# Holding back three weight loads until gather 25 has landed, with four accumulating gathers instead of eight

## The chip, the cores and the metric

The kernel runs on the 8 cores of one Trainium2 chip. All cores run the same program, each on its own 256 rows of the batch; they do not exchange data. The metric is the device time of the slowest core, in microseconds (us). TensorE (PE) multiplies, VectorE (DVE) and ScalarE (ACT) work on tensors, GpSimd (POOL) issues the gathers and SyncE (SP) the plain loads. Each engine executes its own instructions strictly in the order in which they are written; semaphores order them across engines.

## The reference: what is computed

A small network on sparse inputs, in float32:

```
w = clip(onehot(white_indices) @ ft_w.T, -1, 1)      # 2048 x 512, 30 features of 4476 active in a row
b = clip(onehot(black_indices) @ ft_w.T, -1, 1)
h = relu(concat([w, b]) @ w1.T + b1)                 # 512
h = relu(h @ w2.T + b2)                              # 256
h = relu(h @ w3.T + b3)                              # 128
out = h @ wo.T + bo                                  # 2048
```

The one-hot matrix has ones at the listed features; a feature listed twice in a row counts once.

## The kernel before, in words

A core has 256 rows on two sides (white, black), that is four blocks of 128. Three of them are computed on PE and the fourth, `GATHERED_BLOCK`, by gathers.

**The three blocks on PE.** DVE compares indices with tables and makes one-hot tensors (`high_hot`, `low_hot`, L357) in 24 groups, eight to a block. PE multiplies them (`count`, L503), and ACT takes the sign of the counts, which gives the 0/1 matrix `multihot` (L450). The weights are 43 tiles of 128 x 512: 35 for the features, 8 for layer 1. They are loaded by SP in pairs (two tiles, 512 KB) into `stage`, a ring of 8 pairs (L266). Every pair is split in two float32r parts: `high_part`, made by ACT (L460; pair 4 by DVE, L366), and `low_part` = stage - high_part, made by DVE (`make_low`, L249). These parts stand in rings of 6 pairs. PE multiplies every feature tile by three blocks, high part and low part (L508). For tiles 0 to 11 it does all high parts first, then all low parts; from tile 12 (pair 6) on it goes tile by tile. The last five tiles (30 to 34) are multiplied block by block (`end_tiles`), so that block 0 can be clipped (`clip`, DVE L406), turned by four transposes on PE (`turn`, L585), and read back while the others end. Then follows layer 1 (L609, tiles 35 to 42, pairs 17 to 21), layer 2 (L639, L648) and the small rest.

**The gathered block.** POOL issues 30 indirect DMAs (`gather`, L287), one for each of the 30 features; each fetches 128 rows of 2 KB. They go into ten slots of `sums`: two kept ones (gathers 0, 1) and four pairs of slots. In the kernel before, gathers 2 to 9 fill the four pairs of slots, gathers 10 to 17 accumulate onto them (the DMA adds to what is there), and gathers 18 to 29 fill them again. DVE adds a pair of slots to the kept pair (`add_slots`, L386), called a slot add here, and numbered from 0; there are ten. A gather that fills a slot again waits for the slot add that has emptied it. `GATHERED_BEHIND` holds gathers 2 to 9 behind DVE's one-hot groups (a wait on `onehots_ready`).

**What sets the order.** Everything is written out by hand in tables. `ADDED_BEFORE` says ahead of which `make_low(pair)` DVE does a slot add; since DVE goes in order, an add that waits for its gathers holds up all lows behind it. `HIGH_BEFORE` and `HIGH_AFTER` place the high parts of pairs 0 to 5 among ACT's groups and DVE's one-hots. `EARLY_PAIRS` (21 before) is the number of pairs whose parts are made ahead of the clips. SP's load of pair p waits for `low_made` of pair p - 8.

Of the kernel before, what the change touches and what calls it, by code (L numbers as in the profile page):

```python
# [14 lines left out]
HIGHS = -(-FEATURES // TILE)  # L15
# [10 lines left out]
KEPT = 2  # L26
SLOTS = 8


GATHER_PLAN = [(slot, False) for slot in range(KEPT + SLOTS)]  # L30
GATHER_PLAN += [(KEPT + slot, True) for slot in range(SLOTS)]
GATHER_PLAN += [(KEPT + number % SLOTS, False) for number in range(ACTIVE - len(GATHER_PLAN))]
assert len(GATHER_PLAN) == ACTIVE

# [38 lines left out]
RING = 12  # L73
PAIR = 2
PAIRS = -(-TILES // PAIR)
FIRST_PAIRS = RING // PAIR
LAST_TILES = 5

EARLY_PAIRS = (HIGHS - LAST_TILES + RING) // PAIR

HIGH_BEFORE = {4: 0, 6: 1, 9: 2, 13: 3, 20: 5}

HIGH_AFTER = {18: 4}

ADDED_BEFORE = {8: 1, 10: 1, 12: 1, 14: 1, 16: 1, 17: 1, 19: 1, 20: 1}

FIRST_ORDER, SECOND_ORDER, THIRD_ORDER = [*range(8)], [8, 9], [10, 11]

# [5 lines left out]

MARKED_FIRST = 12

GATHERED_BEHIND = {2: 4, 3: 8, 4: 10, 5: 14, 6: 16, 7: 18, 8: 22, 9: 24}

MARKED_AFTER = 14

# [3 lines left out]
def nnue_kernel(nc, indices, code_table, gather_indices, unit_matrix, weight_tiles, feature_rows, w2, w3,  # L106
# [4 lines left out]
    with ExitStack() as ctx:  # L111
# [121 lines left out]
        def wait_low(engine, tile):  # L233
            engine.wait_ge(low_made, tile // PAIR + 1)
# [19 lines left out]
        @block.sync  # L254
        def _(sp):
            sp.dma_start(listed[:, :], gather_indices).then_inc(listed_loaded, 16)
            sp.dma_start(index[:, :], indices).then_inc(index_loaded, 16)
            sp.dma_start(low_codes, code_table[:, COUNTS:COUNTS + TILE, :]).then_inc(low_codes_loaded, 16)
            first = 0
            for c, size in enumerate(CHUNKS):  # L260
                if first >= STAGE_RING:

                    for tile in range(first - STAGE_RING, first + size - STAGE_RING, PAIR):
                        wait_low(sp, tile)
                slot = first % STAGE_RING
                sp.dma_start(stage[:, slot:slot + size, :], weight_tiles[:, first:first + size, :])\  # L266
                    .then_inc(chunk_loaded[c], 16)
                first += size
                if first == STAGE_RING:
                    sp.dma_start(identity[:, :], unit_matrix).then_inc(constants_loaded, 16)  # L270
                    sp.dma_start(bias[:, :], biases).then_inc(constants_loaded, 16)
                    sp.dma_start(bias_out[:, :], bo).then_inc(constants_loaded, 16)

            last_slot = GATHER_PLAN[-1][0]
            sp.wait_ge(gathered[last_slot], 16 * sum(slot == last_slot for slot, _ in GATHER_PLAN))
            sp.dma_start(w2_sb[:, :, :], w2).then_inc(last_weights_loaded, 16)
            sp.dma_start(w3_sb[:, :, :], w3).then_inc(last_weights_loaded, 16)
            sp.wait_ge(layer_read, H1 // TILE + 3 * HALVES)
            sp.dma_start(out, scores[:, :]).then_inc(stored, 16)
            sp.wait_ge(stored, 16)  # L280

        @block.gpsimd
        def _(pool):
# [15 lines left out]
            pool.wait_ge(row_steps, 4)  # L299
            for number in range(1, ACTIVE):  # L300
                if number in GATHERED_BEHIND:
                    pool.wait_ge(onehots_ready, GATHERED_BEHIND[number])
                slot, again = GATHER_PLAN[number]
                if number == MARKED_FIRST:
                    pool.wait_ge(row_steps, 8)
                before = sum(slot == other for other, _ in GATHER_PLAN[:number])
                if again:
                    pool.wait_ge(gathered[slot], 16 * before)
                elif before:

                    filled = [fill for fill, (first, _, at) in enumerate(FILLS)
                              if first - (first - KEPT) % 2 == slot - (slot - KEPT) % 2 and at < number - number % 2]
                    pool.wait_ge(slots_added, filled[-1] + 1)
                gather(number, rows_wanted)

        @block.vector
        def _(dve):
# [84 lines left out]
            def clip(i):  # L402
                dve.wait_ge(transform_done, i + 1)
                if i >= 2:
                    dve.wait_ge(block_turned, i - 1)
                nc.vector.tensor_scalar(clipped[i % 2][:, :], transform[:, TURN_ORDER[i], :], 1.0, -1.0,  # L406
                                        ALU.min, ALU.max).then_inc(transform_clipped, 1)


            clip(0)  # L410
            clip(1)
            for fill in range(added, len(FILLS)):
                add_slots(fill)
            make_hidden0_low(0)
            make_hidden0_low(1)
            for pair in range(EARLY_PAIRS, PAIRS):
                make_low(pair)
            clip(2)
            dve.wait_ge(slots_added, len(FILLS))
            nc.vector.tensor_tensor(sums[:, 0, :], sums[:, 0, :], sums[:, 1, :], ALU.add).then_inc(slots_added, 1)  # L420
            dve.wait_ge(slots_added, len(FILLS) + 1)
            nc.vector.tensor_scalar(sums[:, 0, :], sums[:, 0, :], 1.0, -1.0, ALU.min, ALU.max).then_inc(sums_clipped, 1)
            make_hidden0_low(2)
            make_hidden0_low(3)

            dve.wait_ge(last_weights_loaded, 32)
            nc.vector.tensor_copy(w2_high, w2_sb[:, :, :]).then_inc(w2_parts_made, 1)
# [291 lines left out]
```

## Time and profile before

| | |
|---|---|
| runs | 102.83 us median of 3 (102.32 to 103.03) |
| profiled execution | 101.41 us |
| its span, slowest core (4) | 99.7 us |
| spans of the other cores | 94.7 to 99.3 us |
| busy on core 4 | PE 90.0, DVE 67.0, POOL 48.0, ACT 42.7 us |
| DMA | 20.28 MB, of it 12.18 MB by SP's queue and 7.87 MB by the gathers |

The profile is of one execution. The span of a core runs from its first to its last instruction; the execution's time is 1.7 us more than the span of its slowest core. The views used below are the list of cores, the timeline of an engine (start, duration, engine, line, operation, and in brackets how long the engine had been idle and what released it; the end of the last of several rows' matmuls is modelled), the chain of waits that ended last, the table of windows, and the DMA queues in a window.

### The profile page before, as it was taken

What the parts mean: (1) busy time and instruction counts of PE and PEld (TensorE: products, weight loads), DVE (VectorE), ACT (ScalarE), POOL (GpSimd) and SP (SyncE); (2) the same over time, 40 slices, a digit from 0 to 9 for tenths busy, and PEclk for the clock granted to TensorE, in tenths of its full rate; (3) what the DMA queues carried; (4) which work ended last, traced back from release to release, by engine and by line L of the source; (5) the groups of instructions that cost most, each with busy time, mean ns of one, the idle gap of its engine ahead of it and who ended that gap; (6) DMA issues with size and microseconds to landing.
All of it is one profiled execution on the core that took longest, in us unless ns stands there. A gap on an engine that the chain in (4) does not pass through costs nothing.

```text
span 99.7 us, 1312 instructions; the slowest of 8 cores (94.7 to 99.7 us)
## 1 busy us (share of the span) xinstructions
PE 90.0 (90%) x475; PEld 70.7 (71%) x475; DVE 67.0 (67%) x91; ACT 42.7 (43%) x61; POOL 48.0 (48%) x37
## 2 busy tenths in 40 slices
PE   4998959999989999999999999997509999999982
PEld 1355737667568888888888888884308899999970
DVE  0599999986996063493908576959999861563720
ACT  3126998875960178833334444440002402204342
POOL 7734997884688888787430708265600000000000
PEclk9999995799999999999999999999965599999999
DMA  1899999998678999999999999995437000000000
GB/s 45 149 306 286 309 322 327 310 341 268 155 270 222 279 270 289 295 300 286 288 303 296 349 275 317 293 326 173 118 94 245 25 0 0 0 0 0 0 0 7
DMA packets 7216, 20.28 MB, mean 203 GB/s; under 512 B 1336, under 2 KB 1833, under 8 KB 7209
## 3 DMA queue, kind: packets, MB, share of 16 engines
q1 hardware_dynamic: 4162, 12.18, 38.7%
q0 software_dynamic: 2912, 7.87, 30.2%
q10 hardware_dynamic: 135, 0.13, 0.4%
q8 instruction: 4, 0.07, 0.2%
q14 instruction: 3, 0.02, 0.1%
HBM read 20.18 MB, written 0.00 MB: 202 GB/s over the span
## 4 chain that ended last, share of the span: by engine, by line
DMA 34%; PE 22%; DVE 18%; issue 11%; POOL 10%; ACT 1%; ACTq 0%; DVEq 0%; POOLq 0%
DMA sums<-feature_rows_dram,rows_wanted 34%; PE banks L609 11%; POOL sums L287 8%; DVE high_hot L357 5%; DVE low_hot L357 4%; PE banks L508 4%; DVE sums L386 4%; DVE low_part L249 3%; PE banks L585 3%; PE banks L648 2%; POOL later L295 1%; PE banks L639 1%; PE banks L658 1%; POOL later L293 1%; DVE clipped L406 1%
## 5 line engine op out<-in xcount | busy, mean ns | idle before, releaser
L287 POOL DMA_INDIRECT sums<-feature_rows_dram,rows_wanted x29 | 44.3, 1526 | 22.2 <-DVE sums L386 11.3
L508 PE MATMUL banks<-high_part,multihot 128*128 128x512 f32 x105 | 36.0, 429 | 1.0 <-ACT multihot L450 1.0
L460 ACT ACTIVATE high_part<-stage 128x1024 fp32r<-128x1024 f32 (+1 forms) x21 | 21.9, 1042 | 21.9 <-PE banks L508 21.9
L508 PE MATMUL banks<-low_part,multihot 128*128 128x512 f32 x105 | 30.4, 399 | 0.6 <-DVE low_part L249 0.6
L249 DVE TENSOR_TENSOR low_part<-stage,high_part 128x1024 fp32r<-128x1024 f32 (+1 forms) x22 | 25.5, 1194 | 4.3 <-ACT high_part L460 4.1
L508 PEld LDWEIGHTS banks<-high_part,multihot 128*128 128x128 f32 x105 | 20.9, 201 | 5.9 <-ACT multihot L450 1.7
L508 PEld LDWEIGHTS banks<-low_part,multihot 128*128 128x128 f32 x105 | 20.3, 194 | 5.2 <-DVE low_part L249 1.0
L386 DVE TENSOR_TENSOR sums<-sums 128x1024 f32<-128x1024 f32 x10 | 12.2, 1223 | 11.4 <-DMA sums<-feature_rows_dram,rows_wanted 11.4
L450 ACT ACTIVATE multihot<-banks 128x560 fp32r<-128x560 f32 x24 | 14.5, 645 | 7.5 <-PE banks L503 7.0
L503 PE MATMUL banks<-high_hot,low_hot 120*128 120x140 f16 x96 | 16.4, 306 | 0.9 <-issue 0.3
L503 PEld LDWEIGHTS banks<-high_hot,low_hot 120*128 120x128 f16 x96 | 9.3, 121 | 6.5 <-issue 3.8
L357 DVE TENSOR_TENSOR high_hot<-codes,high 120x1120 f16<-120x1120 f16 (+1 forms) x13 | 9.0, 690 | 1.3 <-PE banks L503 0.9
L478 ACT ACTIVATE hidden_high<-banks 128x512 fp32r<-128x512 f32 x4 | 2.4, 599 | 16.5 <-PE banks L585 16.5
L526 PE MATMUL banks<-zeros 128*128 128x512 f16 x21 | 7.9, 485 | 1.4 <-POOL zeros L292 1.4
L609 PE MATMUL banks<-hidden_high,high_part 128*128 128x256 f32 x32 | 8.6, 287 | 0.0
L609 PE MATMUL banks<-hidden_high,low_part 128*128 128x256 f32 x32 | 8.4, 280 | 0.0
L357 DVE TENSOR_TENSOR low_hot<-codes,low 120x1024 f16<-120x1024 f16 (+1 forms) x13 | 8.3, 638 | 0.0
L609 PE MATMUL banks<-hidden_low,high_part 128*128 128x256 f32 x32 | 7.1, 281 | 0.0
L489 ACT ACTIVATE stage<-banks,bias 128x256 f32<-128x256 f32 (+1 forms) x8 | 3.2, 419 | 7.8 <-PE banks L609 5.1
L609 PEld LDWEIGHTS banks<-hidden_high,low_part 128*128 128x128 f32 x32 | 6.0, 189 | 0.0
L609 PEld LDWEIGHTS banks<-hidden_high,high_part 128*128 128x128 f32 x32 | 6.0, 188 | 0.0
L585 PE MATMUL banks<-identity,clipped 128*128 128x128 f32 x12 | 2.8, 375 | 3.5 <-DVE clipped L406 3.5
(41 smaller groups left out, 44.4 us busy)
## 6 DMA issues: line engine op xcount, KB each, us to landing
stage<-weight_tiles_dram SPq DMA_DIRECT2D x21, 512.0 KB, 9.7
w_sb<-w_dram SPq DMA_DIRECT2D x1, 512.0 KB, 3.9
sums<-feature_rows_dram,rows_wanted POOLq DMA_INDIRECT x29, 10.6
stage<-weight_tiles_dram SPq DMA_DIRECT2D x1, 256.0 KB
codes<-codes_dram ACTq DMA_DIRECT2D x1, 131.2 KB, 2.4
w_sb<-w_dram SPq DMA_DIRECT2D x1, 128.0 KB, 3.9
codes<-codes_dram SPq DMA_DIRECT2D x1, 120.0 KB
identity<-identity_dram SPq DMA_DIRECT2D x1, 64.0 KB
```

Source lines behind the costliest of these rows:

```text
L249: return engine.tensor_tensor(low_part[:, in_ring(pair, RING), :], stage[:, in_ring(pair, STAGE_RING), :], high_part[:, in_ring(pair, RING ...
L287: nc.gpsimd.indirect_dma_start(out=sums[:, slot, :], out_offset=None, in_=feature_rows, in_offset=bass.IndirectOffsetOnAxis(ap=rows[:, num ...
L357: last = nc.vector.tensor_tensor(hot[:, slots, :, :], table.unsqueeze(1).to_broadcast(shape), wanted[:, quads].rearrange("p (g q) -> p g q ...
L386: nc.vector.tensor_tensor(sums[:, 0:KEPT, :], sums[:, 0:KEPT, :], sums[:, slot:slot + 2, :], ALU.add).then_inc(slots_added, 1)
L450: nc.scalar.activation(multihot[:, :, g * GROUP_COLUMNS:(g + 1) * GROUP_COLUMNS].rearrange("p h (q b) -> p h q b", b=QUAD), count_ring[:, ...
L460: nc.scalar.activation(high_part[:, in_ring(pair, RING), :], stage[:, in_ring(pair, STAGE_RING), :], ACT.Copy).then_inc(high_made, 1)
L489: nc.scalar.activation(to, source, ACT.Relu, bias=bias[:, column:column + 1]).then_inc(layer_read, 1)
L503: last = nc.tensor.matmul(count_ring[:, g % COUNT_RING, q, 0:COUNTS], low_hot[:, g % HOT_RING, :, q], high_hot[:, g % HOT_RING, :, q], sta ...
L508: return nc.tensor.matmul(transform[:, b, :], multihot[:, tile, b * TILE:(b + 1) * TILE], part[:, tile % RING, :], start=tile == FIRST_ORD ...
L526: nc.tensor.matmul(transform[:, 0, :], zeros[:, 0:TILE], zeros[:, :], start=True, stop=True)
L585: last = nc.tensor.transpose(turned[i % 2][:, m * TILE:(m + 1) * TILE], source[:, m * TILE:(m + 1) * TILE], identity[:, :])
L609: last = nc.tensor.matmul(layer1[:, t, 0:ROWS], part[:, tile % RING, t * TILE:(t + 1) * TILE], hidden[:, side, m, :], stop=final, start=si ...
```

## The change

Five things are changed together.

1. **Loads.** SP's load of pair 19 (and so those of 20 and 21 behind it) waits until gather 25 has landed.
2. **DVE behind the clips.** `EARLY_PAIRS` is 19: the parts of pairs 19 and 20 are made after the clips, on ACT after the second read-back, on DVE after the last slot adds and the clip of the gathered sums.
3. **Gathers.** Only gathers 10 to 13 accumulate (on slots 6 to 9, so on gathers 6 to 9); 14 to 29 fill slots. There are twelve slot adds, ten ahead of the clips at new places: ahead of pairs 0, 1, 6, 8, 10, 12, 13, 15, 16 and 18. Add 0 takes gathers 0 to 3, add 1 takes 4 and 5, add 2 takes 6, 7, 10, 11, add 3 takes 8, 9, 12, 13, and adds 4 to 11 take 14, 15 and so on to 28, 29.
4. **High part of pair 1** is made by DVE after ten one-hot groups, not by ACT.
5. **Gathers 2 to 9** wait for ACT's groups (`multihot_ready`: 2, 5, 7, 10, 12, 15, 18, 21), not for DVE's one-hots.

```
-GATHER_PLAN += [(KEPT + slot, True) for slot in range(SLOTS)]
+GATHER_PLAN += [(KEPT + slot, True) for slot in range(SLOTS // 2, SLOTS)]
...
-EARLY_PAIRS = (HIGHS - LAST_TILES + RING) // PAIR
+EARLY_PAIRS = (HIGHS - LAST_TILES + RING) // PAIR - 2
+GATHERED_FIRST = 25
-HIGH_BEFORE = {4: 0, 6: 1, 9: 2, 13: 3, 20: 5}
-HIGH_AFTER = {18: 4}
-ADDED_BEFORE = {8: 1, 10: 1, 12: 1, 14: 1, 16: 1, 17: 1, 19: 1, 20: 1}
+HIGH_BEFORE = {4: 0, 9: 2, 13: 3, 20: 5}
+HIGH_AFTER = {10: 1, 18: 4}
+ADDED_BEFORE = {0: 1, 1: 1, 6: 1, 8: 1, 10: 1, 12: 1, 13: 1, 15: 1, 16: 1, 18: 1}
...
-GATHERED_BEHIND = {2: 4, 3: 8, 4: 10, 5: 14, 6: 16, 7: 18, 8: 22, 9: 24}
+GATHERED_BEHIND = {2: 2, 3: 5, 4: 7, 5: 10, 6: 12, 7: 15, 8: 18, 9: 21}
...
+                if first == PAIR * EARLY_PAIRS:
+                    slot = GATHER_PLAN[GATHERED_FIRST][0]
+                    sp.wait_ge(gathered[slot], 16 * sum(slot == other for other, _ in GATHER_PLAN[:GATHERED_FIRST + 1]))
...
-                    pool.wait_ge(onehots_ready, GATHERED_BEHIND[number])
+                    pool.wait_ge(multihot_ready, GATHERED_BEHIND[number])
...
             clip(0)
             clip(1)
+            make_hidden0_low(0)
+            make_hidden0_low(1)
+            clip(2)
             for fill in range(added, len(FILLS)):
                 add_slots(fill)
-            make_hidden0_low(0)
-            make_hidden0_low(1)
-            for pair in range(EARLY_PAIRS, PAIRS):
-                make_low(pair)
-            clip(2)
...
+            make_low(EARLY_PAIRS)
+            make_low(EARLY_PAIRS + 1)
             make_hidden0_low(2)
             make_hidden0_low(3)
+            for pair in range(EARLY_PAIRS + 2, PAIRS):
+                make_low(pair)
```

Below, `gathered2` to `gathered9` are the semaphores of the slots, `high_made` counts ACT's high parts, and the number of a `chunk` is that of its pair. DVE behind its last one-hots, before:

```order
L357 TENSOR_TENSOR low_hot<-codes,low 120x1024
L249 TENSOR_TENSOR low_part<-stage,high_part 128x1024 [waits chunk0_loaded,high_made]
L249 TENSOR_TENSOR low_part<-stage,high_part 128x1024 [waits chunk1_loaded,high_made]
L249 TENSOR_TENSOR low_part<-stage,high_part 128x1024 [waits chunk2_loaded,high_made]
L249 TENSOR_TENSOR low_part<-stage,high_part 128x1024 [waits chunk3_loaded,high_made]
L249 TENSOR_TENSOR low_part<-stage,high_part 128x1024 [waits chunk4_loaded,high_made_dve]
L249 TENSOR_TENSOR low_part<-stage,high_part 128x1024 [waits chunk5_loaded,high_made]
L249 TENSOR_TENSOR low_part<-stage,high_part 128x1024 [waits chunk6_loaded,high_made]
L249 TENSOR_TENSOR low_part<-stage,high_part 128x1024 [waits chunk7_loaded,high_made]
L386 TENSOR_TENSOR sums<-sums 128x1024 [waits gathered2,gathered3,gathered1,gathered0]
L249 TENSOR_TENSOR low_part<-stage,high_part 128x1024 [waits chunk8_loaded,high_made]
```

and in the change:

```order
L362 TENSOR_TENSOR low_hot<-codes,low 120x1024
L391 TENSOR_TENSOR sums<-sums 128x1024 [waits gathered2,gathered3,gathered1,gathered0]
L251 TENSOR_TENSOR low_part<-stage,high_part 128x1024 [waits chunk0_loaded,high_made]
L391 TENSOR_TENSOR sums<-sums 128x1024 [waits gathered5,gathered4,slots_added]
L251 TENSOR_TENSOR low_part<-stage,high_part 128x1024 [waits chunk1_loaded,high_made_dve]
L251 TENSOR_TENSOR low_part<-stage,high_part 128x1024 [waits chunk2_loaded,high_made]
L251 TENSOR_TENSOR low_part<-stage,high_part 128x1024 [waits chunk3_loaded,high_made]
L251 TENSOR_TENSOR low_part<-stage,high_part 128x1024 [waits chunk4_loaded,high_made_dve]
L251 TENSOR_TENSOR low_part<-stage,high_part 128x1024 [waits chunk5_loaded,high_made]
L391 TENSOR_TENSOR sums<-sums 128x1024 [waits gathered7,gathered6,slots_added]
L251 TENSOR_TENSOR low_part<-stage,high_part 128x1024 [waits chunk6_loaded,high_made]
```

Before, no slot add stood ahead of the lows of pairs 0 to 7; now adds 0 and 1 stand ahead of pairs 0 and 1, and add 2, which needs gathers 10 and 11, ahead of pair 6. DVE from its last early lows to the clips, before:

```order
L249 TENSOR_TENSOR low_part<-stage,high_part 128x1024 [waits chunk17_loaded,high_made]
L249 TENSOR_TENSOR low_part<-stage,high_part 128x1024 [waits chunk18_loaded,high_made]
L386 TENSOR_TENSOR sums<-sums 128x1024 [waits gathered7,gathered6,slots_added]
L249 TENSOR_TENSOR low_part<-stage,high_part 128x1024 [waits chunk19_loaded,high_made]
L386 TENSOR_TENSOR sums<-sums 128x1024 [waits gathered9,gathered8,slots_added]
L249 TENSOR_TENSOR low_part<-stage,high_part 128x1024 [waits chunk20_loaded,high_made]
L406 TENSOR_SCALAR clipped<-banks 128x512 [waits transform_done] x2
```

and in the change, up to the parts behind the clips:

```order
L251 TENSOR_TENSOR low_part<-stage,high_part 128x1024 [waits chunk17_loaded,high_made]
L391 TENSOR_TENSOR sums<-sums 128x1024 [waits gathered5,gathered4,slots_added]
L251 TENSOR_TENSOR low_part<-stage,high_part 128x1024 [waits chunk18_loaded,high_made]
L411 TENSOR_SCALAR clipped<-banks 128x512 [waits transform_done] x2
L404 TENSOR_TENSOR hidden_low<-banks,hidden_high 128x4x128 [waits hidden0_high_made] x2
L411 TENSOR_SCALAR clipped<-banks 128x512 [waits block_turned,transform_done]
L391 TENSOR_TENSOR sums<-sums 128x1024 [waits gathered7,gathered6,slots_added]
L391 TENSOR_TENSOR sums<-sums 128x1024 [waits gathered9,gathered8,slots_added]
L423 TENSOR_TENSOR sums<-sums 128x512 [waits slots_added]
L425 TENSOR_SCALAR sums<-sums 128x512 [waits slots_added]
L251 TENSOR_TENSOR low_part<-stage,high_part 128x1024 [waits chunk19_loaded,high_made]
L251 TENSOR_TENSOR low_part<-stage,high_part 128x1024 [waits chunk20_loaded,high_made]
```

The lows of pairs 19 and 20 and two slot adds that stood ahead of the clips are gone from there; one add stands between the lows of pairs 17 and 18.

## Rows read from the trace of the kernel before

**Rows 1.** All cores: span and mean granted TensorE clock.

```profile
core 0: 95.4 us, clock 0.982
...
core 4: 99.7 us, clock 0.949
...
core 6: 94.7 us, clock 0.982
core 7: 99.3 us, clock 0.981
```

**Rows 2.** Chain of waits that ended last, core 4: start us, us, what.

```profile
49.97 15.91 DMA sums<-feature_rows_dram,rows_wanted
...
69.42 1.22 DVE sums L386
...
73.96 0.69 DVE clipped L406
```

**Rows 3.** Timeline of PE, core 4: start us, us, engine, line, operation.

```profile
14.32 0.49 PE L508 MATMUL banks<-high_part,multihot 128*128 128x512 f32 x1 [1.04 <-ACT multihot L450]
...
28.09 5.05 PE L508 MATMUL banks<-high_part,multihot 128*128 128x512 f32 x20
32.97 8.32 PE L508 MATMUL banks<-low_part,multihot 128*128 128x512 f32 x36
...
41.81 0.84 PE L508 MATMUL banks<-low_part,multihot 128*128 128x512 f32 x3
...
68.42 0.50 PE L508 MATMUL banks<-low_part,multihot 128*128 128x512 f32 x1 [0.61 <-DVE low_part L249]
...
70.81 0.39 PE L508 MATMUL banks<-low_part,multihot 128*128 128x512 f32 x1
74.70 1.11 PE L585 MATMUL banks<-identity,clipped 128*128 128x128 f32 x4 [3.49 <-DVE clipped L406]
```

**Rows 4.** Timeline of DVE, core 4.

```profile
24.67 6.89 DVE L249 TENSOR_TENSOR low_part<-stage,high_part 128x1024 fp32r<-128x1024 f32 x6
...
41.36 1.23 DVE L386 TENSOR_TENSOR sums<-sums 128x1024 f32<-128x1024 f32 x1 [3.10 <-DMA sums<-feature_rows_dram,rows_wanted]
...
46.49 1.22 DVE L386 TENSOR_TENSOR sums<-sums 128x1024 f32<-128x1024 f32 x1 [1.63 <-DMA sums<-feature_rows_dram,rows_wanted]
...
66.00 1.23 DVE L386 TENSOR_TENSOR sums<-sums 128x1024 f32<-128x1024 f32 x1 [1.42 <-DMA sums<-feature_rows_dram,rows_wanted]
67.14 2.36 DVE L249 TENSOR_TENSOR low_part<-stage,high_part 128x1024 fp32r<-128x1024 f32 x2
```

**Rows 5.** Windows of core 4: each engine's busy us, then PEclk, DMA share, GB/s.

```profile
15.00:18.50 3.50, 3.50 (x19) 2.46 (x17) 3.40 (x8) 2.62 (x5) 2.89 (x3) 0.52 0.98 322
75.00:80.00 5.00, 5.00 (x17) 4.12 (x16) 4.44 (x6) 1.72 (x3) 0.00 (x0) 0.50 0.42 134
```

**Rows 6.** Timeline of DVE, core 6: the second clip.

```profile
71.91 0.69 DVE L406 TENSOR_SCALAR clipped<-banks 128x512 f32<-128x512 f32 x1 [0.46 <-PE banks L508]
```

**Rows 7.** Timeline of POOL, core 4: gathers 2, 9, 10, 11.

```profile
8.89 6.95 POOL L287 DMA_INDIRECT sums<-feature_rows_dram,rows_wanted  x1 [2.59 <-DVE low_hot L357]
...
25.52 1.18 POOL L287 DMA_INDIRECT sums<-feature_rows_dram,rows_wanted  x1 [1.33 <-issue]
27.01 2.60 POOL L287 DMA_INDIRECT sums<-feature_rows_dram,rows_wanted  x1 [0.30 <-issue]
29.91 1.93 POOL L287 DMA_INDIRECT sums<-feature_rows_dram,rows_wanted  x1 [0.31 <-issue]
```

**Rows 8.** Timeline of ACT, core 4: the last four groups.

```profile
26.89 2.23 ACT L450 ACTIVATE multihot<-banks 128x560 fp32r<-128x560 f32 x4
```

**Rows 9.** DMA packets and gather queue, core 4, 42 to 52 us.

```profile
DMA packets 1071, 2.94 MB, mean 294 GB/s; under 512 B 120, under 2 KB 120, under 8 KB 1069
...
q0 software_dynamic: 536, 0.98, 53.7%
```

**Rows 10.** Gather queue, core 4, 64 to 68 us.

```profile
q0 software_dynamic: 322, 1.04, 79.8%
```

## The prediction

> **What bounds the kernel now.** The list of cores comes first [rows 1]: spans of 94.7 to 99.7 us, and the core that sets the time, core 4, has a granted clock of 0.949 where the quickest, core 6, has 0.982. So the same program loses time on PE to waits and to the clock in some cores and not in others, and one must ask where. The page has PE busy 90% of core 4's span, so what matters are its few waits.
>
> The timeline of PE [rows 3] shows them: 1.04 us at 14.32 for ACT's groups, 0.61 us at 68.42 for the low part of pair 17, and 3.49 us ahead of the first transposes at 74.70, for the clip. The clip does not wait for PE: block 0 ended before 71 (PE's last product of blocks 0 and 1 begins at 70.81 and ends at 71.2). The chain of waits [rows 2] says what held the clip: 15.91 us of gathers in flight up to 65.88, then DVE's slot adds at 69.42 and later, then the clip at 73.96. DVE goes in order, and it was held at 66.00 by a wait of 1.42 us for gathers [rows 4]; behind that stood lows 17, 18, an add, low 19, an add and low 20, eight us of work ahead of the clips. After that wait PE's clock fell: in 75 to 80 us it is granted 0.50 of full speed, 1.2 GHz where it has 2.4 GHz elsewhere [rows 5].
>
> What both cost together can be read from core 6, which is spared: there the second clip starts at 71.91, 0.46 us after DVE had run dry, released by PE [rows 6]. From that instant (blocks 0 and 1 done) to the end of the span are 94.7 - 71.9 = 22.8 us on core 6; on core 4 it is 99.7 - 71.2 = 28.5 us. So **the wait at the clips and the slow clock behind it cost core 4 5.7 us**.
>
> **The change part by part** (core 4 throughout).
>
> *Behind the clips.* In the change DVE has behind low 17 one add (9), low 18 and the clips; lows 19 and 20 and two adds are gone from ahead of them, 4 x 1.2 = 4.9 us. Also all adds come relatively earlier, and four fewer gathers accumulate. That last is worth much: from 42 to 52 us the gather queue moved 0.98 MB, 3.7 gathers of 0.262 MB, with 53.7% of the engines, so 1.43 us of all engines for each accumulating one; from 64 to 68 us it moved 1.04 MB with 79.8%, 0.80 us for each plain one [rows 9, 10]. Four times 0.63 are 2.5 us of transfer less, and a queue that shares the engines with weight loads (2.7 us a gather in rows 9) gains twice that. I expect the last gathers well before 70, DVE idle when block 0 ends, and so **-5.7 us** (bounds: 0 if DVE is as late as before, -5.7). The wait for low 17 goes with it, **-0.6**.
>
> *What the parts behind the clips cost.* From the end of block 1 (time T) I count with rows of before: the second turn waits for the clip (as on core 6, included in 22.8); clip 2 ends at T+3.8; two adds, the last sum and its clip end at T+7.3; low 19 at T+8.4, low 20 at T+9.6, the third and fourth `hidden0_low` at T+10.9. PE reaches tile 38 (pair 19) at T+8.1 and wants its low part at T+8.3, and the second side's `hidden0_low` at T+10.7. Both are short waits, **+0.35** in sum (bounds 0 and 1.5). ACT's high parts of 19 to 21 (2.7 us) lie between T+2 and T+5, ahead of the turn at T+6, at nothing while the loads have landed.
>
> *The held loads*, 1.31 MB, take 4.5 us at 294 GB/s [rows 9] from gather 25 on. Gather 25 should land by 63, the loads by 69, and they are wanted at T+2, beyond 73. At nothing; without that cover each us of lateness is a us on the path.
>
> *The start.* ACT loses one high part ahead of block 0's last groups, so the 1.04 us wait at 14.32 goes; DVE gains a cast of 0.7 us, and without its waits for PE still ends its one-hots at about 24.0 instead of 24.67. PE then follows DVE instead of trailing it by 3 us and begins the 20 high products at about 25.9 instead of 28.09. These take 4.9 us, and from 32.97 to tile 12's low part at 41.81 are 8.8 [rows 3]. So PE wants low 6 at 39.6, 2.2 us earlier than before.
>
> *But low 6 now stands behind add 2*, which needs gather 11. Before, gather 11 was issued by 31.84 [rows 7] and DVE's first add, which waited for it, went at 41.36 [rows 4]: 9.5 us from issue to landing. Now gather 9 waits for the 21st group; before that was 27.45 (the first of four from 26.89, [rows 8]), now I take 26.0, since ACT and PE are 1 to 2 us ahead; gather 9 before went at 25.52, so gathers 10 and 11 go 0.8 us later. Against that the loads of pairs 8 to 13, which share the engines, come 1.6 us later, since adds 0 and 1 (2 x 1.15) delay the lows that release them. I take gather 11 at 41.0, near the row of 41.36 (bounds: 38.5, if it lands 6.3 us behind an issue at 32.2; 43.6, if the gate opens at 27.5). Add 2 (1.15) and low 6 (1.22) behind it: 43.4. **+1.6 us** against 41.81 (bounds -2.2, where PE is the limit, to +4.2).
>
> *The clock.* PE would then stand for 3.8 us (39.6 to 43.4). The wait of 3.49 at the clips was followed by the lower clock, and so was the one of 1.04 at 14.32, for some 3.5 us at 0.52 [rows 5]; that loses half of it. **+1.7** (bounds 0, and 3.4 for twice that stretch).
>
> *Later adds.* Add 3, ahead of pair 8, needs gather 13, which came 5.1 us behind gather 11 before (41.36 to 46.49, [rows 4]): 46.1, so low 8 at 48.5, wanted at 43.4 + 5.5 = 48.9. Just covered. Adds 4 to 9 have two pairs of PE time (2.7 us each) for gathers of 1.5 us each: nothing.
>
> Sum: -5.7 - 0.6 + 0.35 + 1.6 + 1.7 = -2.65. The profiled execution of 101.41 becomes 98.8; the runs' median stands 1.4 above it, so the time is 102.83 - 2.65 = **100.2 us**. The gathers' late landing is thus the term that decides.
>
> The issue of gather 2 took 6.95 us while DVE compared without a pause; gathers 10 and 11, issued under DVE's subtractions, took 2.60 and 1.93 [rows 7]. The Trainium skill (SBUF — State Buffer, "SBUF: two separate sides") says that GpSimd and VectorE share a port pair by an exclusive lock, and that VectorE operations with two SBUF inputs can hold it. By that rule the trace's long issues agree, and adds 0 and 1, such operations, lengthen DVE's busy stretch over gathers 11 and 12.
>
> **The rivals.**
>
> *Gathers in time.* With weight loads 1.6 us later and the queue free, gathers 10 to 13 land some 2 us sooner (gather 11 at 39): low 6 at 41.4 to 42, and no lower clock behind the shorter wait, as core 6 was spared one at the clips. Then +0.1 - 5.7 - 0.6 + 0.35 = -5.85, **97.0 us**. For it: half of DMA's time is gathers. Against it: gathers are issued one behind the other and later than before.
>
> *Given back.* Low 6 at 44.5 and the slow clock for twice the stretch, +2.7 + 3.4 - 5.95 = +0.15, **103.0 us**. For it: core 4 had it that way at the clips; the time is that of the slowest of eight cores.
>
> *Adds on the path, slower than before.* Add 2 ahead of low 6 and add 3 ahead of low 8 both hold PE. It decides once gather 11 lands later than 43.2: then low 6 comes at 45.6 and gather 13, at 48.3 or more, holds low 8 too: +4.2 + 3.4 - 5.95 = +1.65, **104.5 us**. For it: 9.5 us from issue to landing, and slack of 0.4 us at pair 8. Against it: fewer bytes in flight.
>
> *Long issues.* By lengths of [rows 7], gather 11's issue under two adds takes 2.60 instead of 1.93; low 6 comes 0.7 later: **100.9 us**. The skill's rule above is what would make it so; the sum's 41.0 has the row's length in it.
>
> *The change does not take the wait away.* If gathers 24 and 25 land later than 70, add 9 holds the clips and the loads come late. I see no row for it: gather 25 is freed by add 5, ahead of pair 12. It is counted with the adds on the path.
>
> **How the numbers follow.** Forecast 0.42, gathers in time 0.20, given back 0.18, adds on the path 0.15, long issues 0.05. The forecast's own range is 98.7 to 101.9 (clock 0 to 3.4, gather 11 within 1.5 us). The 8-in-10 range leaves out the outer half of the slower case and the outer part of the faster one: 96.6 to 103.8. A measurement of this kernel tells 1% from no change. Faster by over 1% (under 101.8): 0.20 + 0.40 + 0.03 = 0.63; within 1%: 0.20; slower: 0.17.
>
> **What would show it.** PE: no wait at 14; a wait ahead of tile 12's low part that DVE's low part ends, at 43 to 44, with a lower clock in the slices behind; transposes within 1 us of block 1's end on all cores; short waits in layer 1. DVE: the third slot add begins as a gather lands, at 41. POOL: last gather landed before 70. SP: load of pair 19 at about 60 to 63. I am wrong if add 2 finds its gathers landed (then faster), or if PE waits at the clips again or for pair 8 (then slower).

## The result: slower, where faster was forecast

The changed kernel takes 102.75 us (median of 20 runs, 101.38 to 103.95); the kernel before, run beside it, 102.27 us (20 runs, 99.88 to 103.09). The ratio is **1.018 (95% interval 1.009 to 1.027): slower**. It compares only executions in which neither half of the chip was disturbed, which is why it is not the quotient of the medians (1.005). How much slower is not settled: the same two kernels once more (e1 below) gave 1.011 (1.004 to 1.017), so the first interval leaves 2% open and the second lies below it. What both exclude is the forecast, 100.2 us, 2.6% faster.

The list of cores after, to be read beside [rows 1]:

```profile
core 0: 98.1 us, clock 0.965
core 1: 96.4 us, clock 0.982
...
core 4: 97.2 us, clock 0.982
core 5: 100.7 us, clock 0.966
core 6: 98.9 us, clock 0.983
core 7: 100.8 us, clock 0.966
```

Before, the slowest core had 99.7 us and the quickest 94.7. Now both ends are later, and the late ones stand together: cores 0 to 3 have 96.4 to 98.1 us, three of cores 4 to 7 have 98.9 to 100.8. So two things must be explained: what all cores have, and what the second group has besides.

The page of core 7, the parts on its engines and on PE's clock:

```profile
PE 89.8 (89%) x475; PEld 70.6 (70%) x475; DVE 69.8 (69%) x94; ACT 41.7 (41%) x60; POOL 50.4 (50%) x37
...
PE   4999999799489999901999999999999999999982
...
DVE  0599999999999200009999996799103689995720
...
PEclk9999999999859999999599999999999999999999
```

A slice is 2.5 us. DVE is idle (0) in four slices on end, 35 to 45 us, and PE (0 and 1) in two, 43 to 48; the clock falls twice, at 25 to 30 and at 48 to 50. From there to the end nothing is left of the wait at the clips that bound the kernel before.

The waits of core 7, in us: total, how many, longest:

```profile
DVE sums L391 <- DMA sums<-feature_rows_dram,rows_wanted: 13.1, 3, 11.8
...
POOL sums L292 <- ACT multihot L457: 8.1, 4, 4.4
...
PE banks L515 <- DVE low_part L251: 4.5, 1, 4.5
```

The three belong together. Read in order of time, on core 7, first ACT, whose groups release the gathers (start us, us, operation, and in brackets how long the engine had stood and what ended it):

```profile
22.95 0.64 ACT L457 ACTIVATE multihot<-banks 128x560 fp32r<-128x560 f32 x1 [0.46 <-PE banks L510]
25.94 0.64 ACT L457 ACTIVATE multihot<-banks 128x560 fp32r<-128x560 f32 x1 [2.35 <-PE banks L510]
26.48 1.05 ACT L467 ACTIVATE high_part<-stage 128x1024 fp32r<-128x1024 f32 x1
27.42 2.21 ACT L457 ACTIVATE multihot<-banks 128x560 fp32r<-128x560 f32 x4
```

ACT stands for 2.35 us ahead of its 20th group (there are 24; four follow the high part). The row names PE, but PE had long been done. Counted back from its last group in the same way, the products that this group needs begin at 22.89 and end at 23.58, so ACT had its input ready for those 2.35 us; PE itself stood later, until ACT had taken a group:

```profile
22.89 0.69 PE L510 MATMUL banks<-high_hot,low_hot 120*128 120x140 f16 x4
...
26.73 0.67 PE L510 MATMUL banks<-high_hot,low_hot 120*128 120x140 f16 x4 [1.41 <-ACT multihot L457]
```

The 21st group, on which gather 9 now waits, is the first of the four from 27.42. POOL's gathers 9, 10 and 11 on core 7:

```profile
28.82 2.02 POOL L292 DMA_INDIRECT sums<-feature_rows_dram,rows_wanted  x1 [4.40 <-ACT multihot L457]
31.11 2.65 POOL L292 DMA_INDIRECT sums<-feature_rows_dram,rows_wanted  x1 [0.27 <-issue]
34.03 1.56 POOL L292 DMA_INDIRECT sums<-feature_rows_dram,rows_wanted  x1 [0.27 <-issue]
```

The 21st group ends at 28.0. Gather 9 goes 3.3 us later than in [rows 7], and gather 11's issue ends at 35.59 instead of 31.84. Then DVE's add 2, and PE's first product with the low part of pair 6 (tile 12):

```profile
45.18 1.23 DVE L391 TENSOR_TENSOR sums<-sums 128x1024 f32<-128x1024 f32 x1 [11.75 <-DMA sums<-feature_rows_dram,rows_wanted]
```

```profile
47.59 0.80 PE L515 MATMUL banks<-low_part,multihot 128*128 128x512 f32 x1 [4.51 <-DVE low_part L251]
```

In [rows 3] tile 12's low part came at 41.81, and no wait stood before it. The two windows behind (as in [rows 5]) show the lower clock after this wait, and when it is back:

```profile
47.60:50.50 2.90, 2.90 (x7) 2.32 (x8) 2.90 (x3) 0.00 (x0) 2.63 (x2) 0.50 0.78 206
50.50:54.00 3.50, 3.50 (x16) 2.85 (x15) 3.50 (x4) 1.06 (x1) 2.96 (x3) 0.94 1.00 309
```

Core 0 has the same chain without the stall. Its ACT went from group to group with 0.35 us between, and its gathers 9 and 11 and add 2 are:

```profile
26.22 1.93 POOL L292 DMA_INDIRECT sums<-feature_rows_dram,rows_wanted  x1 [2.07 <-ACT multihot L457]
...
31.38 1.93 POOL L292 DMA_INDIRECT sums<-feature_rows_dram,rows_wanted  x1 [0.30 <-issue]
```

```profile
41.75 1.23 DVE L391 TENSOR_TENSOR sums<-sums 128x1024 f32<-128x1024 f32 x1 [8.74 <-DMA sums<-feature_rows_dram,rows_wanted]
```

At the other end the change did what it says. DVE and PE of core 7 at the clips:

```profile
75.53 0.69 DVE L411 TENSOR_SCALAR clipped<-banks 128x512 f32<-128x512 f32 x1 [4.69 <-PE banks L515]
77.80 0.69 DVE L411 TENSOR_SCALAR clipped<-banks 128x512 f32<-128x512 f32 x1 [1.58 <-PE banks L515]
```

```profile
77.60 0.60 PE L592 MATMUL banks<-identity,clipped 128*128 128x128 f32 x4
...
86.55 0.39 PE L616 MATMUL banks<-hidden_high,low_part 128*128 128x256 f32 x1 [0.24 <-DVE low_part L251]
```

DVE now waits for PE, not PE for the clip: the transposes follow the last product of block 1 at once, where [rows 3] had 3.49 us of waiting. The one wait in layer 1 is 0.24 us, for low 19.

### The profile page after: what moved, and what is told of

Its sections match the earlier page's. It is cut to its first block, busy times and chain, and to the rows that moved or that the text cites. A ratio compares the mean times of both kernels' runs of the same rounds, so it can differ in the third digit from the quotient of the medians.

```text
span 100.8 us, 1317 instructions; the slowest of 8 cores (96.4 to 100.8 us)
## 1 busy us (share of the span) xinstructions
PE 89.8 (89%) x475; PEld 70.6 (70%) x475; DVE 69.8 (69%) x94; ACT 41.7 (41%) x60; POOL 50.4 (50%) x37
## 3 DMA queue, kind: packets, MB, share of 16 engines
q0 software_dynamic: 2656, 7.87, 26.6%
## 4 chain that ended last, share of the span: by engine, by line
PE 52%; DVE 19%; DMA 14%; issue 6%; POOL 3%; ACT 3%; SPq 0%; ACTq 0%; DVEq 0%; POOLq 0%
PE banks L515 34%; DMA sums<-feature_rows_dram,rows_wanted 11%; PE banks L616 7%; DVE high_hot L362 5%; PE banks L510 5%; DVE low_hot L362 5%; DMA index<-indices_dram 3%; POOL sums L292 3%; DVE sums L391 3%; DVE low_part L251 2%; PE banks L655 2%; ACT multihot L457 1%; PE banks L592 1%; PE banks L646 1%; ACT high_part L467 1%
## 5 line engine op out<-in xcount | busy, mean ns | idle before, releaser
L292 POOL DMA_INDIRECT sums<-feature_rows_dram,rows_wanted x29 | 46.6, 1607 | 17.6 <-ACT multihot L457 8.1
L515 PE MATMUL banks<-high_part,multihot 128*128 128x512 f32 x105 | 35.4, 426 | 0.1
L467 ACT ACTIVATE high_part<-stage 128x1024 fp32r<-128x1024 f32 (+1 forms) x20 | 20.5, 1036 | 25.5 <-PE banks L515 23.9
L391 DVE TENSOR_TENSOR sums<-sums 128x1024 f32<-128x1024 f32 x12 | 14.7, 1222 | 13.3 <-DMA sums<-feature_rows_dram,rows_wanted 13.1
L533 PE MATMUL banks<-zeros 128*128 128x512 f16 x21 | 8.7, 530 | 1.4 <-POOL zeros L297 1.4
L411 DVE TENSOR_SCALAR clipped<-banks 128x512 f32<-128x512 f32 x3 | 2.1, 692 | 6.8 <-PE banks L515 6.8
```

Source lines behind the costliest of these rows:

```text
L292: nc.gpsimd.indirect_dma_start(out=sums[:, slot, :], out_offset=None, in_=feature_rows, in_offset=bass.IndirectOffsetOnAxis(ap=rows[:, num ...
L391: nc.vector.tensor_tensor(sums[:, 0:KEPT, :], sums[:, 0:KEPT, :], sums[:, slot:slot + 2, :], ALU.add).then_inc(slots_added, 1)
L467: nc.scalar.activation(high_part[:, in_ring(pair, RING), :], stage[:, in_ring(pair, STAGE_RING), :], ACT.Copy).then_inc(high_made, 1)
L515: return nc.tensor.matmul(transform[:, b, :], multihot[:, tile, b * TILE:(b + 1) * TILE], part[:, tile % RING, :], start=tile == FIRST_ORD ...
L533: nc.tensor.matmul(transform[:, 0, :], zeros[:, 0:TILE], zeros[:, :], start=True, stop=True)
```

## The experiments

Two theories stood. **A**: gather 9's gate, now on ACT's groups, opens late, and the add ahead of pair 6 passes that on to PE. **B**: the part behind the clips (held loads, lows 19 and 20 late) costs what it saves. All runs are of the whole computation. Beside each group of experiments the kernel before was run again: median 102.53 us for the first four, 101.48 for e5 to e8, 101.91 for e9 to e12. All of them ran on one chip.

**e1, the changed kernel again.** No edit.

> The changed kernel as it is, beside its variants on the same chip. Every theory: about 1.018 of the kernel before. The second slot-add wait (add 2, ahead of pair 6) holds TensorE 3 to 4.5 us at tile 12 on all cores, gather 9 is issued at 26 on cores 0 to 3 and at 28 to 29 on cores 4 to 7.

Measured: 103.44 us, ratio 1.011 (1.004 to 1.017). Here the other group is late: cores 0 to 3 have 99.0 to 101.2 us and gather 9 at 28.2 to 29.0, cores 4 to 7 have 96.9 to 98.9 us and gather 9 at 26.2 to 26.7. ACT's longest idle times at 22 to 26 us are 1.7 to 2.4 us on cores 0 to 3 and 0.35 on cores 4 to 7. The wait at tile 12 is there on both: 2.8 to 4.5 us on cores 0 to 3, 3.9 to 5.4 on cores 4 to 7, where PE came to it earlier. Core 3 shows one thing more:

```profile
28.78 5.26 POOL L292 DMA_INDIRECT sums<-feature_rows_dram,rows_wanted  x1 [4.42 <-ACT multihot L457]
```

A late gather 9 falls under DVE's five subtractions (27.46 to 33.2 on this core), and its issue took 5.26 us; on core 1 it was 5.33. These are the two slowest cores. On core 0, under the same subtractions, it took 1.12.

**e2, the gates as before.**

```
-GATHERED_BEHIND = {2: 2, 3: 5, 4: 7, 5: 10, 6: 12, 7: 15, 8: 18, 9: 21}
+GATHERED_BEHIND = {2: 4, 3: 8, 4: 10, 5: 14, 6: 16, 7: 18, 8: 22, 9: 24}
...
-pool.wait_ge(multihot_ready, GATHERED_BEHIND[number])
+pool.wait_ge(onehots_ready, GATHERED_BEHIND[number])
```

> Only the gates of gathers 2 to 9 are as before (on VectorE's one-hot groups). Theory A (gathers issued late because their gate hangs on ScalarE's groups, add 2 on the path): gather 9 is issued at about 24.5 on every core instead of 26.2 to 28.8, gather 11 lands 1.5 to 3 us sooner, TensorE's wait at tile 12 shrinks to 1 to 2.5 us, and the slowest core gains 2 to 3 us: 0.985 to 1.0 of before. Rival B (the parts made behind the clips and the held loads cost the time): no change against the changed kernel, 1.018. Rival C (the two further slot adds load VectorE): no change, 1.018.

Measured: 98.98 us, **0.967 (0.961 to 0.972)**, more than expected. Gather 9 goes at 25.0 to 25.7 on all eight cores, add 2 at 39.7 to 41.3, and the late group is gone: spans 95.4 to 97.3. Gather 9 of core 7, then add 2 of core 3, a stalled core, and of core 7:

```profile
25.02 2.00 POOL L292 DMA_INDIRECT sums<-feature_rows_dram,rows_wanted  x1 [0.27 <-issue]
```

```profile
39.67 1.23 DVE L391 TENSOR_TENSOR sums<-sums 128x1024 f32<-128x1024 f32 x1 [6.26 <-DMA sums<-feature_rows_dram,rows_wanted]
```

```profile
41.00 1.23 DVE L391 TENSOR_TENSOR sums<-sums 128x1024 f32<-128x1024 f32 x1 [7.99 <-DMA sums<-feature_rows_dram,rows_wanted]
```

POOL does not wait at all (0.27 us is its own gap between issues). Against the same cores of e1, add 2 comes 5.9 us earlier on core 3 (45.57 there) and 2.2 us earlier on core 7 (43.20). ACT still stalls, on cores 1 and 3 for over 3 us, but no gate hangs on it: on these two PE itself is late and does not wait at tile 12, while the other six still wait there for 2.1 to 3.5 us. B falls: the tail is whole here, and the kernel is 3.3% faster than before.

**e3, add 2 later.** The gates of the change; add 2 ahead of pair 8, add 3 ahead of pair 10, and so on.

```
-ADDED_BEFORE = {0: 1, 1: 1, 6: 1, 8: 1, 10: 1, 12: 1, 13: 1, 15: 1, 16: 1, 18: 1}
+ADDED_BEFORE = {0: 1, 1: 1, 8: 1, 10: 1, 11: 1, 12: 1, 13: 1, 15: 1, 16: 1, 18: 1}
```

> Only the places of adds 2 to 4 differ: ahead of pairs 8, 10 and 11 instead of 6, 8 and 10, the gates stay on ScalarE's groups. Theory A: the wait at tile 12 goes (3.4 to 4.5 us and the lower clock behind it, 1.7 us); the rest stays, so 4 to 6 us less than the changed kernel, 0.96 to 0.975 of before, unless add 2 now holds pair 8 instead. Rival B and C: 1.01 to 1.018. Rival D (the gathers are then freed later, and the clips wait again): TensorE's wait ahead of the first transposes comes back, about 1.0.

Measured: 98.72 us, **0.959 (0.951 to 0.967)**. The gathers are as late as in e1 (gather 9 at 28.6 to 28.8 on cores 1 to 3), but the add that needs them no longer stands ahead of the low part of pair 6. PE's waits ahead of low parts that are left are of 1.7 us at most; the first of core 7:

```profile
46.60 0.96 PE L515 MATMUL banks<-low_part,multihot 128*128 128x512 f32 x3 [1.01 <-DVE low_part L251]
```

Behind waits of this size PE kept its clock (1.000 on six cores, 0.982 on two). So it takes both, the later gate and the earlier add, to do the harm: with add 2 later the late gather 9 costs little, and with gather 9 earlier the early add 2 does.

**e4, both.** e2 and e3 together.

> Both edits: gates on VectorE's one-hots, adds 2 to 4 ahead of pairs 8, 10 and 11. Theory A: no wait at tile 12 or 16 on any core, 0.95 to 0.97 of before. Rival B and C: no better than 1.01.

Measured: 98.36 us, 0.955 (0.948 to 0.963), not to be told from e3. Six cores have 91.5 to 94.1 us at full clock; cores 1 and 3, on which ACT stalls, 96.9 and 96.0. Here the stall hurts in another way. ACT on core 1:

```profile
25.52 0.64 ACT L457 ACTIVATE multihot<-banks 128x560 fp32r<-128x560 f32 x1 [2.63 <-PE banks L510]
27.05 0.64 ACT L457 ACTIVATE multihot<-banks 128x560 fp32r<-128x560 f32 x1 [0.89 <-PE banks L510]
```

PE runs close behind ACT in this stage, stands with it, and its 20 high products begin at 29.73, where core 0 of the changed kernel began at 26.08. They take 6.88 us instead of 4.94, at the lower clock.

**e5, the gate of gather 9 alone.** Only gathers 8 and 9 are let go earlier, still on ACT's groups.

```
-GATHERED_BEHIND = {2: 2, 3: 5, 4: 7, 5: 10, 6: 12, 7: 15, 8: 18, 9: 21}
+GATHERED_BEHIND = {2: 2, 3: 5, 4: 7, 5: 10, 6: 12, 7: 15, 8: 16, 9: 18}
```

> The changed kernel with one edit: gathers 8 and 9 wait for 16 and 18 of ScalarE's groups instead of 18 and 21. Theory A (the gate of gather 9 decides, since the 19th to 21st groups come late where ScalarE stands still): gather 9 is issued at 25 to 26 on every core, the wait at tile 12 is 2 to 3 us as with the gates on VectorE's one-hots, and the time is 0.965 to 0.985 of before. Rival (all eight gates matter, or VectorE's one-hots spread the gathers better): 1.0 to 1.01.

Measured: 99.73 us (98.25 to 100.37) against 101.48 before, 0.983 by the medians, without an interval; still, the longest of its eight runs is shorter than the shortest of the eleven before (100.91). Gather 9 goes at 24.4 to 25.1 on all cores, tile 12 waits 0 to 2.4 us, spans are 93.0 to 96.5. A gate of three groups fewer is enough to turn the loss into a gain; the semaphore as such is not at fault.

**e6, the tail alone.** The kernel before, with its gates, eight accumulating gathers and its adds, and of the change only this:

```
-EARLY_PAIRS = (HIGHS - LAST_TILES + RING) // PAIR
+EARLY_PAIRS = (HIGHS - LAST_TILES + RING) // PAIR - 2
-ADDED_BEFORE = {8: 1, 10: 1, 12: 1, 14: 1, 16: 1, 17: 1, 19: 1, 20: 1}
+ADDED_BEFORE = {8: 1, 10: 1, 12: 1, 14: 1, 16: 1, 17: 1, 18: 1}
```

and the order of DVE behind the first two clips as in the change.

> The kernel before with one part of the change: the parts of pairs 19 and 20 behind the clips, their loads held until gather 25 has landed; eight accumulating gathers, ten adds (seven ahead of the clips, ahead of pairs 8, 10, 12, 14, 16, 17, 18), first stage and gates as before. Theory A (the gain of 5.7 us at the clips comes from fewer works of VectorE between its last waits and the clips): the 3.5 us wait at the first transposes shrinks to under 1.5 us, 0.96 to 0.98 of before. Rival E (without fewer accumulating gathers the last gathers hold VectorE ahead of the clips all the same): the wait stays at 2 to 3.5 us, 0.99 to 1.0.

The kernel as run did not hold the loads of pairs 19 to 21, although the expectation speaks of it; e8 looks at the hold by itself. Measured: 98.95 us, **0.978 (0.972 to 0.984)**; spans 94.4 to 96.7. The slowest core, 3, at its clips:

```profile
71.53 1.38 DVE L406 TENSOR_SCALAR clipped<-banks 128x512 f32<-128x512 f32 x2
```

```profile
72.26 0.66 PE L587 MATMUL banks<-identity,clipped 128*128 128x128 f32 x4
```

The 3.49 us of [rows 3] are gone with no other edit, and with them the lower clock behind; four fewer accumulating gathers were not needed for it. Three adds stand behind the clips here, not two, and two short waits of PE follow on core 3 (0.93 us for the clip of the gathered sums, 0.35 us for low 19): from the end of block 1 to the end it takes 24.4 us, the changed kernel 23.2.

**e8, loads not held.** e4 without the three lines on SP:

```
-                if first == PAIR * EARLY_PAIRS:
-                    slot = GATHER_PLAN[GATHERED_FIRST][0]
-                    sp.wait_ge(gathered[slot], 16 * sum(slot == other for other, _ in GATHER_PLAN[:GATHERED_FIRST + 1]))
```

> The same form with the loads of pairs 19 to 21 not held (they follow as soon as their place in the ring is free); the parts stay behind the clips. Theory A (the held loads cost nothing and give gathers 24 to 29 the engines, but these have 5 us of slack): equal, 0.95 to 0.96 of before. Rival G (the hold is what frees the last gathers in time for the clips): adds 8 and 9 wait, TensorE waits 1 to 3 us ahead of the transposes, 0.97 to 0.99.

Measured: 98.48 us, 0.963 (0.957 to 0.968). Its interval overlaps e4's and e9's, so a gain from the hold is not shown in the time. The trace does show its place: without it the adds ahead of lows 16 to 18 wait 0.5 to 1.9 us for gathers that share the engines with 1.31 MB of weights, and PE waits at 67 to 69 us on five cores, as on core 7:

```profile
68.56 0.50 PE L512 MATMUL banks<-low_part,multihot 128*128 128x512 f32 x1 [1.34 <-DVE low_part L251]
```

**e7, e4 with pair 1's high part back on ACT.**

```
-HIGH_BEFORE = {4: 0, 9: 2, 13: 3, 20: 5}
+HIGH_BEFORE = {4: 0, 6: 1, 9: 2, 13: 3, 20: 5}
-HIGH_AFTER = {10: 1, 18: 4}
+HIGH_AFTER = {18: 4}
```

> The fastest form so far (gates on VectorE's one-hots, adds 2 to 4 ahead of pairs 8, 10, 11) with the high part of pair 1 on ScalarE again. Theory A: the 1.0 us wait of TensorE at 14 us returns, VectorE's one-hots end where TensorE lets them (24 to 24.7); the path is TensorE's from there, so 1 to 2 us slower than that form, 0.965 to 0.98 of before. Rival F (the first stage's gain is given back at later waits for gathers): equal to that form, 0.955.

Measured: 97.10 us, 0.960 (0.955 to 0.965), the lowest median so far, with an interval that overlaps e4's; hence the pair that follows.

**e9 and e10, e4 and e7 again side by side.**

> The form with gates on VectorE's one-hots and adds 2 to 4 ahead of pairs 8, 10, 11 once more, beside the two forms that differ in the high part of pair 1. 0.95 to 0.965 of before; slowest cores are those where ScalarE stands for 2 to 3 us between its 18th and 20th group and TensorE's clock falls behind that.

> The same form with the high part of pair 1 on ScalarE. Rival F, which the first run spoke for (what the earlier start gains is given back): 0.955 to 0.965, equal to the form beside it within 1%. Theory A (first stage's gain of 1 to 2 us reaches the end): 1 to 2% slower than the form beside it.

Measured: e9 98.59 us, 0.961 (0.949 to 0.973); e10 **96.92 us, 0.951 (0.944 to 0.959)**. The intervals overlap, the medians differ by 1.7 us, and only the longest run of e10 (97.47) reaches the shortest of e9 (97.43). In e10 PE has its wait of 1.0 us at 14 again, and yet loses nothing by the end. Its slowest core, 3, and ACT there:

```profile
25.03 1.70 ACT L457 ACTIVATE multihot<-banks 128x560 fp32r<-128x560 f32 x3 [2.32 <-PE banks L510]
```

ACT finds three groups waiting when it goes on and does them in one go, and PE's 20 high products begin at 29.22, in e4's core 1 at 29.73. The spans of the stalled cores are 94.9 and 95.3 in e10, 95.4 and 95.9 in e9. That this is why e10 is ahead of e9 is argued from one execution of each, not shown. e10 has the lowest median of all versions and is faster than both kernels of this case.

**e11, the changed kernel with e7's edit only.**

> The changed kernel with one part undone: the high part of pair 1 is made by ScalarE again. Gates on ScalarE's groups, add 2 ahead of pair 6. Theory A (late gathers through the gate): gather 9 is issued at 27 to 28 on all cores, the wait at tile 12 is 2 to 4 us since TensorE also comes 1 to 2 us later; 1.0 to 1.02 of before. Rival H (the cast on VectorE is what makes ScalarE stand still on some cores and opens the gate late): those cores gain 2 us, 0.985 to 1.0.

Measured: 102.18 us, 1.001 (0.996 to 1.006), so 1% less than e1, though not run beside it. Here PE and ACT run a microsecond later on every core (the wait at 14 is back), and gather 9 goes at 27.2 to 27.7 on all eight. Core 7, gather 9 and tile 12:

```profile
27.73 1.12 POOL L292 DMA_INDIRECT sums<-feature_rows_dram,rows_wanted  x1 [2.28 <-ACT multihot L457]
```

```profile
46.52 1.65 PE L515 MATMUL banks<-low_part,multihot 128*128 128x512 f32 x3 [5.15 <-DVE low_part L251]
```

All spans are 97.2 to 100.8 us. ACT stood for 0.9 us at most in that stretch on all eight. It needs no stall of ACT, then: here the later start alone puts the 21st group 1 us behind, and that is passed on to tile 12. With e2, e3 and e5 this closes the chain of theory A.

**e12, e10 with high part 1 ahead of ACT's 9th group.**

```
-HIGH_BEFORE = {4: 0, 6: 1, 9: 2, 13: 3, 20: 5}
+HIGH_BEFORE = {4: 0, 8: 1, 9: 2, 13: 3, 20: 5}
```

> The form of e10 with the high part of pair 1 two groups later on ScalarE (ahead of its 9th group, not its 7th). TensorE's wait of 1.0 us for the eighth group at 14 us goes. If the path from there is TensorE's: 0.5 to 1 us less than e10, 0.945 to 0.955 of before. If gathers or ScalarE's groups set the pace behind it: equal to e10.

Measured: 97.52 us, 0.953 (0.946 to 0.960), the same as e10. PE's wait at 14 is gone and the time does not move; the slowest core is a stalled one again (core 3, 96.5 us).

## Why the prediction was wrong

*The clips, -5.7, and low 17, -0.6: right for the core they were read from.* From the end of block 1 to the end of the span were forecast 22.8 + 0.35 = 23.15 us. Core 7 has 100.8 - 77.6 = 23.2, core 0 98.1 - 74.9 = 23.2. The short wait for low 19 was 0.24 us. The adds behind the clips and ACT's late high parts lay where the forecast put them. e6 shows that this part alone is worth 2.2%. But 5.7 us is what core 4 had to gain. On core 7, the slowest afterwards, PE had ended blocks 0 and 1 at 71.69:

```profile
75.17 1.12 PE L585 MATMUL banks<-identity,clipped 128*128 128x128 f32 x4 [3.48 <-DVE clipped L406]
```

To its end of 99.3 that was 27.6 us, so the clips gave back 4.4 us there, and ahead of them the change cost 5.9 (71.69 to 77.60): 1.5 us more in all.

*The held loads, nothing: right, on a weaker cover.* They were issued at 63.3 to 66.4 instead of 60 to 63, since gather 25 landed later (at 63.2 to 64.6 on cores 0 to 3), and landed by 72.0 to 76.5, not by 69; ACT's and DVE's parts of them were still in time. The last gather, which should have landed before 70, landed at 71.9 to 75.9 on the six cores whose trace tells it, and on core 7 it was only issued at 67.4; the adds that need it came at 81.70 there and did not wait.

*The start: right.* The wait at 14 went, and core 0's 20 high products begin at 26.08 (forecast 25.9). On core 7 they begin at 28.61, by ACT's stall, and take 5.64 us instead of 4.94 in the lower clock (0.50 at 28 to 30 us); neither is on the path, since PE stands for low 6 afterwards anyway.

*The step that failed is the gate of gather 9, taken at 26.0 with 27.5 as its bound, and through it gather 11 at 41.0.* On cores 0 to 3 of the timed kernel's profile it held: gather 9 at 26.2 to 26.6, add 2 at 40.9 to 41.8, tile 12 at 43.4 to 44.2 (forecast 43.4), spans of 96.4 to 98.1 (the forecast for the span is 99.7 - 2.65 = 97.05), and from the end of its issue to add 2 gather 11 took 8.2 to 8.4 us. On core 7 gather 9 was issued at 28.82, 2.5 us behind the 26.3 of the forecast; the issues of 9 to 11 took 6.8 us instead of 6.3; and gather 11 landed 9.6 us after its issue ended, as in the row of before, where the forecast had allowed 1.1 us for a freer queue. In sum 45.18 instead of 41.0, and tile 12 at 47.59, beyond the bound of 46. The term +1.6 was +5.8 there. All four cores of this half had their gather 9 late, at 28.3 to 28.8.

*Core 4 itself was right by luck.* Its span is 97.2 us where 97.05 was forecast. But its gather 9 went at 28.31 and its tile 12 came 2.2 us late:

```profile
45.58 0.95 PE L515 MATMUL banks<-low_part,multihot 128*128 128x512 f32 x3 [2.75 <-DVE low_part L251]
```

The lower clock that should have cost 1.7 us did not come there, and the two misses cancel.

*The clock, +1.7: right on seven cores, and not on the one it was forecast for.* Seven of eight cores have 0.50 to 0.64 in the 3.4 us behind the wait at tile 12. Core 4, whose wait was the shortest (2.75 us), kept 1.00, and that prices it: from tile 12 to the end of block 1 core 4 needs 28.5 us and core 6, which started 0.1 us later, 30.1. The difference is 1.6 us. The wait of 1.04 us at 14, one of the two rows that this term rests on, was followed by the lower clock on cores 1, 3 and 4 of the kernel before and not on the other five, which had the same wait.

*The later adds: right.* Add 3 found its gathers landed on core 7, and pair 8 was not waited for. The rival "adds on the path" named the cause, gather 11 beyond 43.2, but its second wait did not come; its sum is also 0.4 us too large by its own numbers (low 6 at 45.6 is +3.8, not +4.2). "Given back" (103.0 us) is near the measured 102.75, but with low 6 at 44.5 and a slow stretch twice as long, and neither is what core 7 shows: that its size fits is chance.

*What I should have read.* The prediction followed core 4 alone. Its estimate is that of an ordinary core, while the time is that of the slowest of eight. ACT of core 7 before, at the same place:

```profile
23.58 0.64 ACT L450 ACTIVATE multihot<-banks 128x560 fp32r<-128x560 f32 x1 [1.74 <-PE banks L503]
25.10 1.17 ACT L450 ACTIVATE multihot<-banks 128x560 fp32r<-128x560 f32 x2 [0.88 <-PE banks L503]
```

The stall was there, 1.74 us, and cost the gathers little, since their gates hung on DVE's one-hots: gather 9 went at 25.7 on that core, and at 24.4 to 25.9 on all eight. The change took the gates off an engine that was within 1.5 us everywhere and hung them on one that was 2 us late in one half of the chip. The forecast had costed that at 0.8 us, from one core.

*Long issues* was a rival of 0.7 us. Gather 9's issue did take 2.02 us on core 7 and 1.93 on core 0 instead of 1.18, and 5.26 and 5.33 on two cores of e1, all while DVE added slots or made low parts. The Trainium skill (SBUF — State Buffer, "SBUF: two separate sides") says that GpSimd and VectorE share a port pair by an exclusive lock, which VectorE's operations with two SBUF inputs can hold; the long issues agree with it. But cores 1, 3, 4 and 6 of the changed kernel took 1.00 to 1.09 us under the same operations, and core 0 of e1 1.12 us: the overlap alone does not fix the length.

**Still open:** why ACT stands for up to 3 us with its input ready, on the cores of one half only. No run here was made to find it. The traces do not bear out one guess, that ACT waits for instructions to be loaded: the only packet of an instruction queue in that stretch (16 KB on q8) lies at 24.5 to 25.6 us on core 7, which stalls, but at 23.8 to 24.8 on core 0, which does not, and on core 3 of e1 it was over at 22.5, ahead of a stall that ended at 24.4.

## What to carry to other kernels

The time is that of the slowest core, so before a gate is moved from one engine to another, read the new engine's idle times in that stretch on every core, not on the one in the page; a wait that is harmless on the one is passed on by the other. An add or any step that waits for a transfer belongs behind the work that the bounding engine wants next, and here two pairs later was enough to turn waits of 2.8 to 5.4 us into waits of 1.7 us at most. When a change bundles several edits, one of them (here the clips first) may be worth more alone than the bundle.

## What the runs showed of the hardware

- ACT can stand for 0.5 to 3.2 us with its input ready, at 21 to 28 us of the program, on cores of one half of the chip and for less than 0.5 us on the other: cores 4 to 7 in the profiles of before and after, cores 0 to 3 in e1 to e10 and e12. In e11 the longest was 0.9 us.
- The issue of one indirect gather on POOL takes 0.94 to 1.6 us while DVE is idle. While DVE subtracts or adds without a pause it takes anything from 0.94 to 2.66 us, and 5.26 to 5.33 us three times (cores 1 and 3 of e1, core 3 of e3).
- Waits of PE of 3.4 to 4.5 us at tile 12 were followed by about 3.4 us at half clock on seven cores of eight, at a price of 1.6 us. Shorter waits there went either way: 2.09 us was followed by it (core 6 of e2), 2.42, 2.51 and 2.75 us were not (core 5 of e5, core 2 of e2, core 4 of the changed kernel). Waits of 1.0 to 1.7 us amid products of 512 columns were not (core 7 of e3, 1.00 in 46 to 50 and 56 to 60 us; core 5 of e3, 1.73 us). Of the waits for the clip before, 3.49 us was followed by it on core 4 and 3.45 us was not on core 3. Amid products of 140 columns 1.41 us at 26.73 was (core 7 of the changed kernel), 1.39 us at 26.48 was not (core 3 of e3).
